# Cross-attention with one query transpose: maxima transposed by themselves and subtracted in PSUM

## The chip, the cores and the metric

One Trainium2 chip, the program on all 8 of its cores. Each core works on two of the 16 batch elements; the weights are the same on every core. The metric is the device time of the slowest core, in microseconds.

## What is computed

A layer of cross-attention and a feed-forward layer with a router, both with a residual:

```python
x = x + xattn(layernorm(x), ctx, ctx, Wc, bc)      # 16 heads in 4 groups, head dimension 16
x = x + ffn(layernorm(x), ...)                     # router over 128 experts, top 4, 8 bases, shared part

scores = einsum('bghsd,bgtd->bghst', qh, kh) / 4   # kh = vh = ctx, (16, 128, 64)
probs = softmax(scores, axis=-1)
out = einsum('bghst,bgtd->bghsd', probs, vh)       # then out @ Wc.T + bc
```

x is (16, 128, 256), the context (16, 128, 64), all float32. The feed-forward part multiplies the normalized rows with gate and up weights of 256x1024, with shared ones of 256x256, mixes the eight bases per token and comes down through 128x256 and 256x256.

## The kernel before, in words

Every engine has an order of its own, written out by hand as a list of calls; semaphores tie the lists together, and an engine never passes a call that waits. `n` is the batch element (0 or 1), `h` one of two halves of the heads, `v = 2h + p` one of four units of four heads (a unit has one PSUM bank of 128x512).

Loads: one SP queue, in order: x[0], context, Wc, x[1], bias, four gate and up pieces of 512 KB, router, shared weights, amplitudes, expert scale, down weights. Feed-forward weights are split in a high and a low fp32r part (`weight_hi`, `weight_lo`, L363 and L368 on GpSimd, L540 on ScalarE, L1040 on VectorE); GpSimd does low 0, high 1, low 1, high 2, low 2 in a row, then waits for the second layernorm's variance of element 0, and then does low 3.

Queries: the normalized rows are written in `q_parts` as blocks of 128 columns: for two groups, 16 columns each of high part, low part, high part again, and 16 columns of which one is kept for the maximum. The keys (`k_parts`) hold high, high, low, and a column of -1 in the place that meets the maximum. `transpose_q` turns four blocks of a half, `evacuate_qT` copies them to `qT`. `max_scores(n, v)` (L706) computes scores with queries on the partitions, and `maxima(n, v)` on VectorE (L1055) reduces them over the 128 context rows and writes the maxima into their columns of `q_parts`. `transpose_q_max(n, h)` (L720) turns the same four blocks again, now with the maxima in them, ScalarE copies the 128x512 result to `q_maxT` (L494, L499), and `scores(n, v)` (L735) computes the transposed scores from it, with the maxima subtracted by the column of -1. `exps(n, v)` (L505, the first unit L510 in two halves) takes the exponential from the bank. `values` (L754) multiplies with values and ones, `evacuate_values`, `transpose_values` (L762), `reciprocal` (L1060) and `divide` (L1065) give the attention rows, `transpose_attn` (L768) and `evacuate_attnT` (L520) turn them, and `project` (L785) adds their projection to the bank in which `seed_y` (L778) has put the transposed residual `xcb` (VectorE, `add_bias`, L1047). `y_full` (L529), `y_hi` (L524) and `y_lo` (L1088) make the operands of the feed-forward matmuls (L819); `transpose_x1` (L793) and `stats2_of` (L1096) start the second layernorm.

VectorE's order around this: `maxima(1, 2)`, `square_amplitudes` (L1193, which waits for amplitudes and expert scale), `reciprocal(0, 0)`, `add_powers`, `maxima(1, 3)`, `add_bias(0)`, `divide(0, 0)`, `add_bases_powers`, `reciprocal(0, 1)`, `divide(0, 1)`, `add_bias(1)`. It is the same after the change.

ScalarE's order around this: `exps(1, 0)`, `evacuate_q_max(1, 1)`, `evacuate_attnT(0, 0)`, `exps(1, 1)`, `evacuate_attnT(0, 1)`, `exps(1, 2)`, `exps(1, 3)`, `y_full(0)`, `y_hi(0)`, `evacuate_values(1, 0)`, `evacuate_values(1, 1)`.

TensorE's order is in the diff. `scores(n, v)` with v from 2 on writes the bank of unit v - 2, and so waits until its exponential is through: `pe.wait_ge(probs_done[n], 2 * v - 2)`, where each `exps` adds 2.

Of the kernel before, what the change touches and what calls it, by code (L numbers as in the profile page):

```python
# [24 lines left out]
F32R = mybir.dt.float32r  # L25
# [4 lines left out]
P = 128  # L30
# [3 lines left out]
DH = 16  # L34
# [10 lines left out]
def build(nc, x, ctx_in, wc, bc, w_router, w_gate, w_up, w_down, amplitudes, expert_scale,  # L45
# [20 lines left out]
    with ExitStack() as stack:  # L66
# [62 lines left out]
        q_maxT = two("q_maxT", [P, PAIRS, PER_GROUP, S], F32R)  # L129
# [52 lines left out]
        ps_qmax = bank[0]  # L182
# [30 lines left out]
        q_max_ps, q_max_done = sems("q_max_ps"), sems("q_max_done")  # L213
# [109 lines left out]
        def _(pool):  # L323
# [91 lines left out]

            rsqrt(0)
# [28 lines left out]
        def _(act):  # L445
# [46 lines left out]
            def evacuate_q_max(n, p):  # L492
                act.wait_ge(q_max_ps[n], p + 1)
                nc.scalar.activation(q_maxT[n][:, p, :, :].rearrange("r j s -> r (j s)"), ps_qmax[:, :],  # L494
                                     ACT.Copy).then_inc(q_max_done[n], 2)

            def evacuate_q_max_first(half):
                act.wait_ge(q_max_ps[0], 1)
                nc.scalar.activation(q_maxT[0][:, 0, 2 * half:2 * half + 2, :].rearrange("r j s -> r (j s)"),  # L499
                                     ps_qmax[:, 2 * S * half:2 * S * (half + 1)], ACT.Copy).then_inc(q_max_done[0], 1)  # L500
# [87 lines left out]
            round_constants()  # L588
            k_hi(1)
# [10 lines left out]
            evacuate_q_max_first(0)  # L600
            evacuate_q_max_first(1)
# [4 lines left out]
            evacuate_q_max(0, 1)  # L606
# [4 lines left out]
            evacuate_q_max(1, 0)  # L611
            evacuate_values(0, 1)
            exps(1, 0)
            evacuate_q_max(1, 1)
# [38 lines left out]
        def _(pe):  # L653
# [56 lines left out]
            def transpose_q_max(n, h):  # L710
                pe.wait_ge(max_done[n], 2 * h + 2)
                if h == 1:
                    pe.wait_ge(q_max_done[n], 2)
                elif n == 1:
                    pe.wait_ge(q_max_done[0], 4)
                else:
                    pe.wait_ge(kT_done[0], 1)
                for p in range(PAIRS):
                    for j in range(2):
                        t = nc.tensor.transpose(ps_qmax[:, (2 * p + j) * S:(2 * p + j + 1) * S].bitcast(F32R),  # L720
                                                q_block(n, h, p, j), ident_r[:, :])
                t.then_inc(q_max_ps[n], 1)

# [46 lines left out]
            def seed_y(n):  # L770

                pe.wait_ge(xcb_done, n + 1)
                if n == 0:
                    pe.wait_ge(qT_done[1][1], 2)
                else:
                    pe.wait_ge(q_max_done[1], 4)
# [591 lines left out]
```

## Time and profile before

| | us |
|---|---|
| three timed runs, median | 58.01 |
| lowest and highest | 57.66, 58.66 |
| profiled execution, span of the slowest core (core 1) | 55.9 |
| spans of the eight cores in it | 52.9 to 55.9 |

The profiled execution is shown by its spans only; the time of a run has what lies around the span in it as well, and between the median and this span lie 2.1 us. In core 1's profile TensorE is busy for 79% of the span, VectorE 68%, ScalarE 51% and GpSimd 50%. A row of a timeline gives start and duration in us from the span's start, the engine, the line of the kernel, the operation, what it writes and reads, and how many instructions are merged in it; in brackets the idle time of the engine ahead of it and who ended it.

### The profile page before, as it was taken

How to read it: one execution, taken by the hardware profiler on the slowest of the kernel's cores; microseconds unless marked ns; L12 is line 12 of the kernel's file. 1: busy time of each engine (PE TensorE's matmuls, PEld its weight loads, DVE VectorE, ACT ScalarE, POOL GpSimd, SP SyncE). 2: the span in 40 equal slices, each digit the busy share in tenths (PEclk: the TensorE clock that was granted, in tenths of full speed). 3: DMA queues.
4: the chain of work that ended last, by engine and by line, in shares of the span. 5: the costliest groups of instructions: out<-in, count | busy, mean ns of one | idle time of the engine just before them, and what ended most of it. 6: DMA issues, size and time to landing. Idle time of an engine off the chain costs nothing.

```text
span 55.9 us, 961 instructions; the slowest of 8 cores (52.9 to 55.9 us)
## 1 busy us (share of the span) xinstructions
PE 43.9 (79%) x273; PEld 34.7 (62%) x273; DVE 38.2 (68%) x131; ACT 28.8 (51%) x66; POOL 27.8 (50%) x35
## 2 busy tenths in 40 slices
PE   4995995830999980549999999449999999989900
PEld 3762882620894930349848898238887887879600
DVE  3974799984072399996027899899599988565020
ACT  4607673039966773319589962368531540861100
POOL 4034494325999999920000299944000196887000
PEclk9999999999855999995579999999999999999999
DMA  0586889889987300000000000000000000000211
GB/s 0 138 153 173 166 150 182 198 327 394 341 205 233 122 9 0 0 0 0 0 0 6 0 0 0 0 0 0 12 0 0 0 0 0 0 0 0 94 40 53
DMA packets 3876, 4.19 MB, mean 75 GB/s; under 512 B 800, under 2 KB 2848, under 8 KB 3872
## 3 DMA queue, kind: packets, MB, share of 16 engines
q1 hardware_dynamic: 3872, 4.14, 27.5%
q8 instruction: 2, 0.03, 0.2%
q14 instruction: 2, 0.02, 0.1%
HBM read 3.88 MB, written 0.26 MB: 74 GB/s over the span
## 4 chain that ended last, share of the span: by engine, by line
PE 37%; SPq 19%; DVE 19%; DMA 14%; issue 4%; ACT 1%; DVEq 0%; ACTq 0%
PE bank L819 19%; DMA escale<-in_L_ffn_expert_scale 14%; SPq L306 7%; DVE best L1122 4%; SPq L308 4%; DVE amp_sq L1193 3%; DVE xcb L1047 3%; PE bank L785 3%; PE bank L895 3%; PE bank L754 2%; SPq L309 2%; DVE w_lo L1040 2%; PE bank L735 2%; PE bank L900 2%; SPq L312 1%
## 5 line engine op out<-in xcount | busy, mean ns | idle before, releaser
L368 POOL TENSOR_TENSOR w_lo<-w_all,w_hi 128x1024 fp32r<-128x1024 f32 x4 | 10.3, 2566 | 1.9 <-ACT w_hi L540 1.7
L819 PE MATMUL bank<-w_hi,yT_hi 128*128 128x512 f32 (+1 forms) x22 | 9.1, 413 | 0.0
L1055 DVE TENSOR_REDUCE q_parts<-bank 128x4 fp32r<-128x512 f32 x8 | 5.4, 685 | 4.5 <-PE bank L706 4.5
L819 PE MATMUL bank<-w_hi,yT_lo 128*128 128x512 f32 (+1 forms) x22 | 8.2, 374 | 0.0
L819 PE MATMUL bank<-w_lo,yT_hi 128*128 128x512 f32 (+1 forms) x22 | 8.2, 374 | 0.0
L394 POOL TENSOR_TENSOR rstd<-var,neg_half 128x2 f32<-128x2 f32 x2 | 1.5, 754 | 9.1 <-DVE var L1104 9.1
L735 PE MATMUL bank<-q_maxT,kT 128*128 128x256 f32 x16 | 3.9, 366 | 2.2 <-ACT q_maxT L499 2.2
L1168 DVE SCALAR_TENSOR_TENSOR bases<-bank,coeff,gated 128x128 f32<-128x128 f32 x16 | 4.7, 344 | 0.8 <-PE bank L819 0.8
L735 PEld LDWEIGHTS bank<-q_maxT,kT 128*128 128x128 f32 x16 | 2.8, 234 | 3.6 <-ACT q_maxT L499 2.4
L540 ACT ACTIVATE w_hi<-w_all 128x1024 fp32r<-128x1024 f32 x3 | 3.2, 1055 | 3.2 <-DMA w_all<-in_L_ffn_w_gate 3.2
L819 PEld LDWEIGHTS bank<-w_hi,yT_lo 128*128 128x128 f32 x22 | 4.1, 188 | 0.8
L505 ACT ACTIVATE probs<-bank 128x512 f32<-128x512 f32 x7 | 4.1, 603 | 1.0 <-PE bank L735 0.9
L657 PE MATMUL bank<-const-bfloat16-1.0 128*128 128x256 bf16 x18 | 4.0, 415 | 0.8 <-PEq L1355 0.8
L819 PEld LDWEIGHTS bank<-w_hi,yT_hi 128*128 128x128 f32 x22 | 4.2, 192 | 0.5
L819 PEld LDWEIGHTS bank<-w_lo,yT_hi 128*128 128x128 f32 x22 | 4.2, 190 | 0.5
L720 PE MATMUL bank<-ident_r,q_parts 128*128 128x128 f32 x16 | 2.3, 273 | 2.5 <-DVE q_parts L1055 2.5
L706 PE MATMUL bank<-kT,qT 128*128 128x256 f32 x16 | 4.0, 342 | 0.0
L399 POOL TENSOR_TENSOR sum<-bases 128x512 f32<-128x512 f32 x1 | 1.3, 1294 | 5.5 <-DVE bases L1168 5.5
L570 ACT ACTIVATE tanh_g<-bank,rstd 128x512 f32<-128x512 f32 x4 | 2.7, 684 | 2.5 <-PE bank L819 2.4
L363 POOL TENSOR_TENSOR w_hi<-w_all,const-float32-1.0 128x1024 fp32r<-128x1024 f32 x2 | 3.8, 1896 | 0.0
L720 PEld LDWEIGHTS bank<-ident_r,q_parts 128*128 128x128 f32 x16 | 1.8, 154 | 3.0 <-DVE q_parts L1055 3.0
L657 PEld LDWEIGHTS bank<-const-bfloat16-1.0 128*128 128x128 bf16 x18 | 2.5, 142 | 1.8 <-issue 0.7
(140 smaller groups left out, 110.9 us busy)
## 6 DMA issues: line engine op xcount, KB each, us to landing
w_all<-in_L_ffn_w_gate SPq DMA_DIRECT2D x2, 512.0 KB, 10.0
w_all<-in_L_ffn_w_up SPq DMA_DIRECT2D x2, 512.0 KB, 11.3
rows<-in_x SPq DMA_DIRECT2D x2, 128.0 KB, 3.0
wc_sb<-in_L_xattn_Wc SPq DMA_DIRECT2D x1, 256.0 KB, 3.6
w_all<-in_L_ffn_shared_w_gate SPq DMA_DIRECT2D x1, 256.0 KB, 7.0
w_all<-in_L_ffn_shared_w_up SPq DMA_DIRECT2D x1, 256.0 KB, 9.1
down_sb<-in_L_ffn_shared_w_down SPq DMA_DIRECT2D x1, 256.0 KB, 7.0
out<-out_sb SPq DMA_DIRECT2D x2, 128.0 KB, 2.0
```

The costliest lines, as they stand in the source:

```text
L306: sp.dma_start(piece(w_all, i), src.rearrange("(c p) n -> p c n", p=P)[:, :, half * W:(half + 1) * W]).then_inc(w_loaded[i], 16)
L363: nc.gpsimd.tensor_tensor(piece(w_hi, i), piece(w_all, i), nc.const_aps.tensor(1.0, [P, KC, W], F32), ALU.mult).then_inc(w_hi_done[i], 1)
L368: nc.gpsimd.tensor_tensor(piece(w_lo, i), piece(w_all, i), f32(piece(w_hi, i)), ALU.subtract).then_inc(w_lo_done[i], 1)
L505: nc.scalar.activation(probs[n][v][:, :, :].rearrange("t x s -> t (x s)"), ps_score[v % 2][:, :], ACT.Exp, scale=SCORE_SCALE).then_inc(pro ...
L540: nc.scalar.activation(piece(w_hi, i), piece(w_all, i), ACT.Copy).then_inc(w_hi_done[i], 1)
L657: nc.tensor.matmul(dst[:, 0:W // 2], ones[:, 0:P], ones[:, 0:W // 2], start=True, stop=True)
L706: t = nc.tensor.matmul(ps_max[p][:, 2 * T * j:2 * T * (j + 1)], qT[n][:, h, 2 * p + j, :], kT[:, n, p, :, :].rearrange("r a t -> r (a t)") ...
L720: t = nc.tensor.transpose(ps_qmax[:, (2 * p + j) * S:(2 * p + j + 1) * S].bitcast(F32R), q_block(n, h, p, j), ident_r[:, :])
L735: t = nc.tensor.matmul(ps_score[p][:, 2 * S * a:2 * S * (a + 1)], kT[:, n, p, a, :], q_maxT[n][:, h, 2 * p:2 * p + 2, :].rearrange("r j s ...
L819: t = nc.tensor.matmul(ffn_bank(n, what, half)[:, 0:width], l[n][:, c, :], r[:, c, col:col + width], start=(c == 0 and i == 0), stop=(c == ...
L1055: nc.vector.tensor_reduce(places[:, p, :, :, 3 * DH], ps_max[p][:, :].rearrange("s (j a t) -> s j a t", a=2, t=T), AX.X, ALU.max).then_inc ...
L1168: nc.vector.scalar_tensor_tensor(out=bases[n][:, k, :], in0=src, scalar=coeff[n][:, k:k + 1], in1=gated[half][n][:, i * I:(i + 1) * I], op ...
```

## The change

The queries are turned once. `scores(n, v)` computes the raw transposed scores from `qT` as soon as it is there and leaves the bank open. The maxima go to small tiles `maxes[n][h]` of 128x132 columns, zero but for eight columns; `transpose_max(n, h)` turns them in two transposes (the second shifted by four columns, so that the groups of either head come to rows 0 to 3), ScalarE copies 128x256 to `max_rows`, and `subtract_max(n, v)` adds, for each group, the product of a column of minus the identity, broadcast to 128 columns, and these rows. The key's column of -1 becomes zero. GpSimd clears the four tiles at its start, ScalarE makes the negated columns of the identity.

```diff
+        maxes = [[sb(f"maxes{n}{h}", [P, P + GROUPS], F32R) for h in range(HALVES)] for n in range(B)]
+        max_rows = two("max_rows", [P, HALVES, 2, S], F32R)
+        minus_group = sb("minus_group", [P, GROUPS], F32R)
...
+            for n in range(B):
+                for h in range(HALVES):
+                    nc.gpsimd.memset(f32(maxes[n][h][:, :]), 0.0).then_inc(maxes_zeroed, 1)
             rsqrt(0)
...
+            def evacuate_max(n, h):
+                act.wait_ge(max_rows_ps[n], h + 1)
+                nc.scalar.activation(max_rows[n][:, h, :, :].rearrange("r j s -> r (j s)"),
+                                     ps_rows[:, 2 * S * h:2 * S * (h + 1)], ACT.Copy).then_inc(max_rows_done[n], 1)
...
             def scores(n, v):
 
                 h, p = divmod(v, PAIRS)
-                pe.wait_ge(q_max_done[n], v + 1)
+                pe.wait_ge(kT_done[n], 1)
+                pe.wait_ge(qT_done[h][n], 2)
                 if v >= 2:
                     pe.wait_ge(probs_done[n], 2 * v - 2)
...
                 for a in range(2):
-                    t = nc.tensor.matmul(ps_score[p][:, 2 * S * a:2 * S * (a + 1)], kT[:, n, p, a, :],
-                                         q_maxT[n][:, h, 2 * p:2 * p + 2, :].rearrange("r j s -> r (j s)"),
-                                         start=True, stop=True)
+                    nc.tensor.matmul(ps_score[p][:, 2 * S * a:2 * S * (a + 1)], kT[:, n, p, a, :],
+                                     qT[n][:, h, 2 * p:2 * p + 2, :].rearrange("r j s -> r (j s)"),
+                                     start=(a == 0), stop=False, skip_group_check=True)
+
+            def transpose_max(n, h):
+
+                pe.wait_ge(max_done[n], 2 * h + 2)
+                if n == 1:
+                    pe.wait_ge(max_rows_done[0], h + 1)
+                else:
+                    pe.wait_ge(kT_done[0], 1)
+                for j in range(2):
+                    at = ps_rows[:, 2 * S * h + S * j:2 * S * h + S * (j + 1)]
+                    t = nc.tensor.transpose(at.bitcast(F32R), maxes[n][h][:, GROUPS * j:GROUPS * j + P], ident_r[:, :])
+                t.then_inc(max_rows_ps[n], 1)
+
+            def subtract_max(n, v):
+
+                h, p = divmod(v, PAIRS)
+                pe.wait_ge(max_rows_done[n], h + 1)
+                pe.wait_ge(groups_made, 1)
+                for a in range(2):
+                    g = 2 * p + a
+                    t = nc.tensor.matmul(ps_score[p][:, 2 * S * a:2 * S * (a + 1)],
+                                         minus_group[:, g:g + 1].to_broadcast([P, T]),
+                                         max_rows[n][:, h, :, :].rearrange("r j s -> r (j s)"),
+                                         start=False, stop=(a == 1), skip_group_check=True)
                 t.then_inc(score_ps[n], 1)
...
             max_scores(0, 1)
-            transpose_projection()
-            transpose_q_max(0, 0)
-            max_scores(0, 2)
-            transpose_q(1, 0)
-            max_scores(0, 3)
             scores(0, 0)
             scores(0, 1)
+            transpose_projection()
+            transpose_max(0, 0)
+            max_scores(0, 2)
+            max_scores(0, 3)
+            transpose_q(1, 0)
+            subtract_max(0, 0)
+            subtract_max(0, 1)
             max_scores(1, 0)
-            transpose_q_max(0, 1)
             max_scores(1, 1)
             transpose_q(1, 1)
-            values(0, 0)
+            transpose_max(0, 1)
             scores(0, 2)
             scores(0, 3)
+            subtract_max(0, 2)
+            values(0, 0)
+            subtract_max(0, 3)
             max_scores(1, 2)
             transpose_values(0, 0)
-            transpose_q_max(1, 0)
             max_scores(1, 3)
+            transpose_max(1, 0)
+            scores(1, 0)
+            scores(1, 1)
+            subtract_max(1, 0)
             values(0, 1)
-            scores(1, 0)
-            transpose_q_max(1, 1)
+            subtract_max(1, 1)
             transpose_values(0, 1)
+            transpose_max(1, 1)
             seed_y(0)
             transpose_attn(0, 0)
-            scores(1, 1)
             scores(1, 2)
+            scores(1, 3)
             transpose_attn(0, 1)
             project(0, 0)
-            scores(1, 3)
+            subtract_max(1, 2)
             project(0, 1)
+            subtract_max(1, 3)
             values(1, 0)
             values(1, 1)
             seed_y(1)
...
+                dve.wait_ge(maxes_zeroed, 2 * B)
+                nc.vector.tensor_reduce(maxes[n][h][:, 0:2 * GROUPS].rearrange("s (j g) -> s j g", j=2)[:, :, 2 * p:2 * p + 2],
+                                        ps_max[p][:, :].rearrange("s (j a t) -> s j a t", a=2, t=T),
...
-                nc.vector.memset(f32(k_place(n, 3, 1)[:, :, 0, 0:1]), -1.0).then_inc(consts_made, 1)
+                nc.vector.memset(f32(k_place(n, 3, 1)[:, :, 0, :]), 0.0).then_inc(consts_made, 1)
```

On ScalarE `evacuate_max(n, h)` stands where `evacuate_q_max(n, h)` stood; the rest of its order is unchanged.

## Rows read from the trace of the kernel before

**Rows 1.** Cores: span of three cores and mean granted clock.
```profile
core 0: 55.7 us, clock 0.969
core 1: 55.9 us, clock 0.939
...
core 5: 54.5 us, clock 1.000
```

**Rows 2.** Chain that ended last, core 1: start, us, what.
```profile
19.84 1.91 DVE amp_sq L1193
...
25.68 0.21 PE bank L768
...
26.75 0.43 PE bank L735 x2
27.18 0.85 PE bank L785 x4
```

**Rows 3.** Timeline of core 1, GpSimd's weight splits and VectorE's two `xcb`.
```profile
19.82 1.90 POOL L363 TENSOR_TENSOR w_hi<-w_all,const-float32-1.0 128x1024 fp32r<-128x1024 f32 x1
21.80 2.35 POOL L368 TENSOR_TENSOR w_lo<-w_all,w_hi 128x1024 fp32r<-128x1024 f32 x1
...
22.47 1.96 DVE L1047 SCALAR_TENSOR_TENSOR xcb<-bias_bc,bias_mean,xc 128x256 f32<-128x256 f32 x1
...
25.05 0.47 DVE L1047 SCALAR_TENSOR_TENSOR xcb<-bias_bc,bias_mean,xc 128x256 f32<-128x256 f32 x1
```

**Rows 4.** Timeline of core 0, the same place.
```profile
21.14 0.69 DVE L1055 TENSOR_REDUCE q_parts<-bank 128x4 fp32r<-128x512 f32 x1 [1.04 <-PE bank L706]
...
22.78 2.36 POOL L368 TENSOR_TENSOR w_lo<-w_all,w_hi 128x1024 fp32r<-128x1024 f32 x1
...
23.45 1.97 DVE L1047 SCALAR_TENSOR_TENSOR xcb<-bias_bc,bias_mean,xc 128x256 f32<-128x256 f32 x1
```

**Rows 5.** Timeline of core 1 behind the projection, TensorE and VectorE.
```profile
27.96 1.35 PE L754 MATMUL bank<-probs,v_ones 128*32 128x256 f32 x16
...
29.00 0.43 DVE L1088 TENSOR_TENSOR yT_lo<-yT,yT_hi 128x256 fp32r<-128x256 f32 x1 [2.85 <-ACT yT_hi L524]
...
29.52 0.38 PE L793 MATMUL bank<-ident_f,yT 128*128 128x128 f32 x2
...
29.93 0.43 DVE L1096 BATCH_NORM_STATS2 stats<-bank 128x6 f32<-128x256 f32 x1 [0.32 <-PE bank L793]
```

**Rows 6.** Timeline of core 5 behind the wait.
```profile
24.81 0.72 PE L735 MATMUL bank<-q_maxT,kT 128*128 128x256 f32 x4
...
25.36 0.27 PE L768 MATMUL bank<-ident_f,attn 128*128 128x128 f32 x1
25.39 0.60 ACT L505 ACTIVATE probs<-bank 128x512 f32<-128x512 f32 x1
...
28.68 0.43 DVE L1096 BATCH_NORM_STATS2 stats<-bank 128x6 f32<-128x256 f32 x1
```

**Rows 7.** Timeline of core 1, GpSimd at the start.
```profile
0.73 0.20 POOL L324 MEMSET ident_f<- 128x128 f32 x1 [0.29 <-POOLq L1355]
...
3.77 0.59 POOL L333 TENSOR_TENSOR rstd<-var_eps,neg_half 128x1 f32<-128x1 f32 x1 [2.25 <-DVE var_eps L1005]
```

**Rows 8.** Timeline of core 1, ScalarE behind the wait.
```profile
25.07 0.28 ACT L520 ACTIVATE attnT<-bank 128x128 f32<-128x128 f32 x1 [1.23 <-PE bank L768]
25.37 0.60 ACT L505 ACTIVATE probs<-bank 128x512 f32<-128x512 f32 x1
...
27.28 0.60 ACT L505 ACTIVATE probs<-bank 128x512 f32<-128x512 f32 x1 [0.57 <-PE bank L735]
28.07 0.38 ACT L529 ACTIVATE yT<-bank 128x256 f32<-128x256 f32 x1 [0.20 <-PE bank L785]
28.49 0.42 ACT L524 ACTIVATE yT_hi<-yT 128x256 fp32r<-128x256 f32 x1
```

**Rows 9.** Page, core 1: granted TensorE clock in 40 slices, in tenths.
```profile
PEclk9999999999855999995579999999999999999999
```

More of the change, by code:

```diff
@@ L181, in build @@
         ps_k, ps_q, ps_max, ps_score = (bank[0], bank[6]), bank[1:3], bank[3:5], bank[5:7]
-        ps_qmax = bank[0]
+        ps_rows = bank[0]
         ps_w = bank[7]
@@ L490, in evacuate_qT, with negate_groups @@
                                      ACT.Copy).then_inc(qT_done[p][n], 2)
[L492 to L500, printed above, removed]
+            def negate_groups():
+                act.wait_ge(ident_made, 1)
+                nc.scalar.activation(minus_group[:, :], ident_f[:, 0:GROUPS], ACT.Copy, scale=-1.0).then_inc(groups_made, 1)
+            def evacuate_max(n, h):
+                act.wait_ge(max_rows_ps[n], h + 1)
+                nc.scalar.activation(max_rows[n][:, h, :, :].rearrange("r j s -> r (j s)"),
+                                     ps_rows[:, 2 * S * h:2 * S * (h + 1)], ACT.Copy).then_inc(max_rows_done[n], 1)
             def exps(n, v):
@@ L588, in _ @@
             round_constants()
+            negate_groups()
             k_hi(1)
@@ L599, in _ @@
             evacuate_wcT()
-            evacuate_q_max_first(0)
-            evacuate_q_max_first(1)
+            evacuate_max(0, 0)
             evacuate_qT(1, 0)
@@ L605, in _ @@
             exps(0, 1)
-            evacuate_q_max(0, 1)
+            evacuate_max(0, 1)
             evacuate_qT(1, 1)
@@ L610, in _ @@
             exps(0, 3)
-            evacuate_q_max(1, 0)
+            evacuate_max(1, 0)
             evacuate_values(0, 1)
             exps(1, 0)
-            evacuate_q_max(1, 1)
+            evacuate_max(1, 1)
             evacuate_attnT(0, 0)
@@ L708, in max_scores @@
                 t.then_inc(max_ps[n], 1)
[L710 to L722, printed above, removed]
             def scores(n, v):
                 h, p = divmod(v, PAIRS)
-                pe.wait_ge(q_max_done[n], v + 1)
+                pe.wait_ge(kT_done[n], 1)
+                pe.wait_ge(qT_done[h][n], 2)
                 if v >= 2:
@@ L775, in seed_y @@
                 else:
-                    pe.wait_ge(q_max_done[1], 4)
+                    pe.wait_ge(max_rows_done[1], HALVES)
                 for c in range(KC):
@@ L1053, in maxima @@
                 h, p = divmod(v, PAIRS)
-                places = q_parts[n][:, 4 * h:4 * h + 4, :, :].rearrange("s (j p) a r -> s p j a r", p=PAIRS)
-                nc.vector.tensor_reduce(places[:, p, :, :, 3 * DH], ps_max[p][:, :].rearrange("s (j a t) -> s j a t", a=2, t=T),
+                dve.wait_ge(maxes_zeroed, 2 * B)
+                nc.vector.tensor_reduce(maxes[n][h][:, 0:2 * GROUPS].rearrange("s (j g) -> s j g", j=2)[:, :, 2 * p:2 * p + 2],
+                                        ps_max[p][:, :].rearrange("s (j a t) -> s j a t", a=2, t=T),
                                         AX.X, ALU.max).then_inc(max_done[n], 1)
```

4 lines of the change are left out of this document (2 added, 2 removed).

## The prediction

> **What bounds the kernel now.** I read the first line of the page, then the cores, then the chain that ended last, then the timelines of single engines around the places that the chain names. The span is 55.9 us on core 1, and core 0 is only 0.2 us behind [rows 1], so two cores must get faster before the time falls, and one is enough to raise it. The runs shown have a median of 58.01 us, which is 2.1 us over this span; I take these 2.1 us as unchanged and work out the change of the span.
>
> The chain runs through the vector engine until 24.4 us. `square_amplitudes` waits for its load and starts at 19.84 [rows 2]; then comes `maxima(1, 3)`, then `add_bias(0)`, which writes `xcb`. The reader is to see that `xcb` starts at 22.47 and takes 1.96 us, and that it ends at 24.43, 0.28 us after GpSimd's `weight_lo(2)` (21.80 + 2.35 = 24.15) [rows 3]. On core 0 the same two end at 25.42 and 25.14, again 0.28 apart [rows 4]. So `xcb` is not late because of the attention work before it: it is held until GpSimd is through. The squares show the same: GpSimd's `weight_hi(2)` ends at 21.72, the squares at 21.75. TensorE stands idle ahead of `seed_y(0)`, which needs `xcb`. Whatever the change saves on scores and maxima of the first half of the attention is saved in front of this wait, and is lost there.
>
> The Trainium skill says why (page "SBUF — State Buffer", section "Who interferes with whom"): VectorE and GpSimd share a port pair under an exclusive lock, a VectorE instruction with two SBUF inputs contends with a GpSimd instruction that reads SBUF, and the one that issues later waits for the whole of the other. The trace agrees, with the 0.28 us on two cores. By that rule the four added GpSimd memsets, which only write, hold no VectorE instruction; were it otherwise, the start would lose up to the 0.8 us that they last.
>
> Behind the wait comes a tight stretch of TensorE and ScalarE (24.4 to 30 us), and then the feed-forward part, which I take as rigid: on core 1 from the start of `stats2_of(0)` to the end are 55.9 - 29.93 = 26.0 us, on core 5 54.5 - 28.68 = 25.8 us, though the two start 1.25 us apart [rows 1, 5, 6].
>
> **Before the wait.** Sixteen transposes of query blocks go, eight transposes of maxima and sixteen accumulating matmuls of 256 columns come. At the half clock two matmuls of 256 columns cost 0.43 us and a transpose 0.21 [rows 2]; that transpose is one in full fp32, and I take those in fp32r as between half as dear and as dear. So TensorE gets 16 x 0.215 = 3.4 us more and between 8 x 0.1 and 8 x 0.21 less: 1.7 to 2.6 us net at the half clock, about half of that at the full one. About half of it lies before `xcb`, where TensorE has idle time. The copies of maxima shrink (256 columns instead of 512), the eight reduces keep their 128x512 input and their 0.69 us [rows 4]. I take the sum before the wait as 0. Its bounds are -2.2 us (`xcb` goes ahead of GpSimd) and +1.0 us (VectorE is held twice), both among the rivals.
>
> The start: four memsets of 132 columns on GpSimd, by the row of 128 columns 4 x 0.20 = 0.8 us, inside 2.25 us in which it waits for `var_eps` [rows 7]. The constant of four columns on ScalarE costs no more than a 128x128 copy (0.28 [rows 8]) and lies before the queries exist; two memsets on VectorE grow from 4 to 64 columns, at most 2 x 0.20. Without their cover these are 0.3 us and 0.4 us. The `xcb` end hangs on GpSimd's chain of weight splits, begun near 13 us by a loaded weight, not on the start. Value 0, at most +0.4.
>
> **Behind the wait.** This is the part that decides. Before, the order is seed, `transpose_attn(0, 0)`, `scores(1, 1)`, `scores(1, 2)`, `transpose_attn(0, 1)`, `project(0, 0)`, `scores(1, 3)`, `project(0, 1)`. Now `scores(1, 1)` and its subtraction are done earlier, but that buys nothing, since on ScalarE `exps(1, 1)` stays queued behind `evacuate_attnT(0, 0)`, which ends at 25.35; `exps(1, 1)` runs from 25.37 to 25.97 as before [rows 8]. What moves is `scores(1, 3)`: it now stands directly behind `scores(1, 2)`, ahead of `transpose_attn(0, 1)` and `project(0, 0)`, and it needs the bank that `exps(1, 1)` is still reading (`probs_done[1]` at 4). TensorE is in order, so from about 25.4 to 26.0 it stands, and the attention transpose and the projection, which ran in that time, are now queued behind the waiting matmul. And at the other end `subtract_max(1, 3)` stands behind `project(0, 1)`, while `y_full(0)` on ScalarE stands behind `exps(1, 3)`, which needs that subtraction. Before, these two exponentials were over in time for the projection's result.
>
> The sum on core 1, all durations from [rows 2, 8]:
> `exps(1, 1)` ends 25.97; `scores(1, 3)` starts 0.05 later and takes 0.43: 26.45. Attention transpose 0.21: 26.66. `project(0, 0)` 0.85: 27.51. `subtract_max(1, 2)` 0.43: 27.94. `project(0, 1)` 0.85: 28.79. `subtract_max(1, 3)` 0.43: 29.22. `exps(1, 3)` starts 0.1 later and takes 0.60: 29.92, with `y_full(0)` following at about 29.85. Before it started at 28.07: 1.8 us later.
> Then `y_hi(0)` 0.42 behind (30.27 to 30.69), `y_lo(0)` 0.09 behind its end (30.78), and `stats2_of(0)` behind its 0.43 and the 0.2 of the mean: 31.4. By TensorE's side: from the start of `values(1, 0)` to `transpose_x1(0)` were 29.52 - 27.96 = 1.56 us; of them the first half of the values (0.65) is now over before `values(1, 1)` gets its probabilities at 29.97, so the transpose comes at 29.97 + 0.91 = 30.9 and `stats2_of(0)` 0.41 behind it: 31.3. `stats2_of(0)` was at 29.93 [rows 5]. So **+1.5 us**; about 0.3 of the 1.8 is given back, because `y_full(0)` was waiting for nobody before, since TensorE came to `transpose_x1(0)` 1.45 us behind its start.
>
> Core 5 had the full clock. There four matmuls took 25.36 - 24.81 = 0.55 us, so 0.27 for two; the projection of four I put at 0.55 too (estimate). `exps(1, 1)` ended 25.99: + 0.05 + 0.27 + 0.11 + 0.55 + 0.27 + 0.55 + 0.27 = 28.06, exps 0.1 + 0.60, `y_full(0)` 28.7, `stats2_of(0)` 1.5 behind, as on core 1: 30.2 against 28.68 [rows 6]. The same +1.5, so it doesn't hang on the clock.
>
> Sum: 0 + 1.5 on every core: span 57.4, time 58.01 + 1.5 = **59.5 us**. The forecast's own range, with the start's +0.4 and 0.4 either way for the terms of the sum: 59.0 to 60.1.
>
> **Rivals.**
> *VectorE is held twice.* `maxima(1, 2)` on core 0 ends at 21.83, and `weight_lo(2)` starts at 22.78 [rows 4]: the squares come in between with 0.95 us to spare. Ahead of `max_scores(1, 2)` TensorE now has two subtractions besides, 2 x 0.43 = 0.86 at the half clock, and a wait for the copied maxima. If the squares miss the gap, they end with GpSimd at 25.2, the last maxima take 0.69 and `xcb`, then free, 0.47 as the second one [rows 3]: 26.4, 1.0 us later than 25.42. Time 59.5 + 1.0 = 60.5. For it: the two numbers are close, and one core is enough. Against: core 0 is the slow one only by its late loads, and its clock need not be half.
> *`xcb` goes ahead (the other side).* Should `maxima(1, 3)` be over before 21.80, `xcb` comes in ahead of `weight_lo(2)` and ends about 22.2, 2.2 us earlier; the time is 58.01 + 1.5 - 2.2 = 57.3. It decides where the squares start before `weight_hi(2)` (19.84, against 19.82) [rows 2, 3]. Against: it must come so on cores 0 and 1 both, and the load's landing is not changed.
> *The clock comes back.* Core 1's granted clock falls to 0.5 (1.2 GHz) in slices 18 and 19 [rows 9], just behind the idle time ahead of the seed. From `exps(1, 1)` to `stats2_of(0)` it takes 4.56 us, core 5, with a clock of 1.000 throughout, 3.29 [rows 1, 5, 6, 8]. TensorE has more to do now ahead of the seed; if the clock stays full, core 1 gets 1.3 us back, and core 0 sets the end: 55.7 + 1.5 = 57.2, time 59.3. It softens the loss and can't turn it, as core 0 is too near.
> *The stall isn't there.* If the bank's wait is short and the stretch absorbs the moved matmuls, nothing is left: 58.0. Against: the queue orders are in the diff and no engine can pass them.
>
> **Chances.** Forecast 0.58 (59.5), held twice 0.13 (60.5), clock 0.12 (59.3), no stall 0.12 (58.0), `xcb` ahead 0.05 (57.3). The range goes from 58.0 to 60.9: it leaves out `xcb` ahead, part of no stall, and held twice with the start's 0.4 on top. About 2% is what a measurement here can tell from no change: 56.85 and 59.17. Slower by more: 0.85 of the forecast, all of held twice, half of the clock: 0.49 + 0.13 + 0.06 = 0.68. Faster by more: 0.04, nearly all of the last case with a little more saved. Within: 0.28.
>
> **What would show it.** Right: on TensorE an idle time before `scores(1, 3)` released by `exps(1, 1)`, ScalarE idle between `exps(1, 1)` and `exps(1, 2)`, `y_full(0)` 2.7 us behind the end of `exps(1, 1)` at the full clock and 3.9 at the half (2.1 on core 1 before), `xcb` still 0.28 behind GpSimd, and 26 us from `stats2_of(0)` to the end. Wrong: `xcb` ending at another distance from `weight_lo(2)`, squares that end with `weight_lo(2)` instead of `weight_hi(2)`, or a tail that shrinks.

## The result and the profile after

| | before | after |
|---|---|---|
| median of the runs, us | 58.03 (4 runs) | 60.95 (4 runs) |
| lowest and highest, us | 57.66, 58.66 | 60.54, 61.17 |
| ratio after / before, 95% interval | | 1.054 (1.045 to 1.063) |
| slowest core's span, profiled execution, us | 55.9 | 58.5 |
| slowest core's span, median over runs, us | 56.2 (29 runs) | 58.2 (4 runs) |
| a run's own time less that span, us | 1.73 to 1.83 (every run of before) | 2.50 to 2.87 |

The change costs 2.9 us; 59.5 was forecast, with a range up to 60.9. Two thirds of the loss lie inside the span and 0.9 us lie outside it. (In some executions the cores of one die show a lower clock and the run is some per cent longer; the ratios leave such runs out, the medians and ranges don't.)

The cores of after; those of before are in [rows 1]:

```profile
core 0: 58.2 us, clock 0.912
...
core 3: 58.5 us, clock 0.971
...
core 5: 58.0 us, clock 0.912
```

Timeline of core 3 of after, VectorE's and GpSimd's rows of the place where `xcb` is held; of before [rows 3, 4] answer to them.

```profile
15.60 3.62 DVE L1046 SCALAR_TENSOR_TENSOR q_parts<-xc,rstd,q_parts 128x64 fp32r<-128x64 f32 x2
...
23.48 0.69 DVE L1079 TENSOR_REDUCE maxes<-bank 128x4 fp32r<-128x512 f32 x1 [2.65 <-PE bank L711]
24.09 1.84 DVE L1218 TENSOR_TENSOR amp_sq<-amp 128x16 f32<-128x16 f32 x1
...
26.05 0.68 DVE L1079 TENSOR_REDUCE maxes<-bank 128x4 fp32r<-128x512 f32 x1
26.65 0.48 DVE L1071 SCALAR_TENSOR_TENSOR xcb<-bias_bc,bias_mean,xc 128x256 f32<-128x256 f32 x1
...
23.52 2.38 POOL L371 TENSOR_TENSOR w_lo<-w_all,w_hi 128x1024 fp32r<-128x1024 f32 x1
```

`maxima(1, 2)` starts at 23.48, when GpSimd is about to begin `weight_lo(2)`. The squares of 16 columns, which follow, last 1.84 us and end at 25.93, with GpSimd (25.90); the last maxima run only then, and `xcb` ends at 27.13, 1.23 us behind `weight_lo(2)` instead of 0.28. It is so on six cores (1, 2, 3, 4, 6 and 7), with 1.22 or 1.23. On cores 0 and 5 the distance is still 0.27 and 0.29.

Why the maxima come so late stands in the chain that ended last, core 3 (start, us, what):

```profile
16.40 2.92 issue
19.32 0.52 PE bank L698 x4
19.84 0.17 PE bank L740 x2
20.00 0.74 PE bank L727 x4
20.75 0.53 PE bank L750 x2
21.27 1.01 PE bank L770 x8
22.29 0.73 PE bank L750 x2
23.02 0.44 PE bank L711 x2
23.48 0.69 DVE maxes L1079
24.17 1.76 DVE amp_sq L1218
```

TensorE idles for 2.92 us ahead of `transpose_q(1, 1)` (L698). That call waits for the low parts of its queries, which VectorE finishes at 19.22 (the row of 3.62 us above: two instructions of 64 columns held beside GpSimd's weight splits). What was ready before stands behind it in TensorE's list: transposed maxima (L740), two scores (L727), two subtractions (L750) and values (L770), 3.2 us in all, and only then come the scores that `maxima(1, 2)` needs (L711). From `transpose_q(1, 1)` to `maxima(1, 2)` are 4.16 us here. On core 0 of before TensorE idled almost as long, but from there to the maxima at 21.14 [rows 4] were only 2.56:

```profile
18.58 0.51 PE L693 MATMUL bank<-ident_r,q_parts 128*128 128x128 f32 x4 [2.51 <-issue]
```

The cores of after bear it out. On the six that were held twice TensorE idled 2.69 to 2.92 us ahead of `transpose_q(1, 1)`; on cores 0 and 5, which escaped, it did not idle there, and the call came at 16.34 and 15.15.

Behind the wait, the same chain:

```profile
27.94 0.60 ACT probs L510
28.54 0.14 issue
28.67 0.47 PE bank L727 x2
29.15 0.11 PE bank L784
29.26 0.45 PE bank L801 x4
29.70 0.23 PE bank L750 x2
29.94 0.44 PE bank L801 x4
30.38 0.25 PE bank L750 x2
30.72 0.61 ACT probs L510
```

This is the predicted stall step by step: `exps(1, 1)`, then `scores(1, 3)` which waited for it, attention transpose, projection, subtraction, projection, subtraction, and the last exponential. `y_full(0)` starts at 31.21, 2.67 us behind the end of `exps(1, 1)`; 2.7 were forecast at the full clock. Where the clock is half it is more. ScalarE on core 0, to be read against [rows 8]:

```profile
26.12 0.59 ACT L510 ACTIVATE probs<-bank 128x512 f32<-128x512 f32 x1
...
29.21 0.60 ACT L510 ACTIVATE probs<-bank 128x512 f32<-128x512 f32 x1 [1.06 <-PE bank L750]
30.49 0.60 ACT L510 ACTIVATE probs<-bank 128x512 f32<-128x512 f32 x1 [0.68 <-PE bank L750]
30.99 0.38 ACT L534 ACTIVATE yT<-bank 128x256 f32<-128x256 f32 x1
```

From the end of `xcb` to the second statistics were 4.22 to 4.27 us at the full clock and 5.50 to 5.81 at the half (cores 1 and 7); now they are 5.54 to 5.96 and 7.52 to 7.80. So cores 0 and 5, which escaped the second hold, are as slow as the others: over 25 to 29 us their granted clock was 0.50, that of the six others 1.00.

The sum closes on two cores of one clock. Core 0 of before: `weight_lo(2)` ends at 25.14, `xcb` 0.28 behind, statistics 4.22 behind, tail 26.06: 55.70. Core 3 of after: 25.90 + 1.23 + 5.54 + 25.83 = 58.50. The differences are 0.76 (the weight split came later; it differs by up to 2.6 us between the cores of one execution of before, 22.58 to 25.14, so this part can't be put down to the change), 0.95 (held twice), 1.32 (the stretch behind) and -0.23.

### The profile page after: what moved, and what is told of

Same layout as the page of the kernel before. It is cut to its first block, busy times and chain, and to the rows that moved or that the text cites. A ratio compares the mean times of both kernels' runs of the same rounds, so it can differ in the third digit from the quotient of the medians.

```text
span 58.5 us, 995 instructions; the slowest of 8 cores (55.9 to 58.5 us)
## 1 busy us (share of the span) xinstructions
PE 46.4 (79%) x281; PEld 36.8 (63%) x281; DVE 39.4 (67%) x131; ACT 27.6 (47%) x66; POOL 28.4 (49%) x39
## 4 chain that ended last, share of the span: by engine, by line
PE 63%; DVE 16%; issue 13%; ACT 3%; ACTq 0%; DVEq 0%
PE bank L835 18%; PE bank L662 7%; PE bank L711 5%; PE bank L750 4%; PE bank L727 4%; PE bank L669 3%; DVE best L1147 3%; PE bank L698 3%; DVE amp_sq L1218 3%; PE bank L770 3%; PE bank L911 3%; DVE maxes L1079 2%; ACT probs L510 2%; DVE w_lo L1064 2%; PE bank L686 2%
## 5 line engine op out<-in xcount | busy, mean ns | idle before, releaser
L1079 DVE TENSOR_REDUCE maxes<-bank 128x4 fp32r<-128x512 f32 x8 | 5.2, 680 | 3.0 <-PE bank L711 3.0
L1046 DVE SCALAR_TENSOR_TENSOR q_parts<-xc,rstd,q_parts 128x64 fp32r<-128x64 f32 x6 | 4.8, 840 | 0.0
L698 PE MATMUL bank<-ident_r,q_parts 128*128 128x128 f32 x16 | 2.2, 290 | 2.9 <-issue 2.9
L750 PE MATMUL bank<-max_rows,minus_group 128*128 128x256 f32 x16 | 4.2, 360 | 0.0
L727 PE MATMUL bank<-qT,kT 128*128 128x256 f32 x16 | 3.6, 348 | 0.7 <-ACT probs L510 0.7
L669 PE MATMUL bank<-wc_sb,average 128*128 128x256 f32 x4 | 2.0, 667 | 2.6 <-issue 2.6
L711 PE MATMUL bank<-kT,qT 128*128 128x256 f32 x16 | 3.7, 355 | 0.2 <-issue 0.2
L698 PEld LDWEIGHTS bank<-ident_r,q_parts 128*128 128x128 f32 x16 | 1.9, 162 | 3.2 <-issue 3.1
```

Of the source, the lines that this page charges most:

```text
L698: t = nc.tensor.transpose(ps_q[h][:, (2 * p + j) * S:(2 * p + j + 1) * S].bitcast(F32R), q_block(n, h, p, j), ident_r[:, :])
L711: t = nc.tensor.matmul(ps_max[p][:, 2 * T * j:2 * T * (j + 1)], qT[n][:, h, 2 * p + j, :], kT[:, n, p, :, :].rearrange("r a t -> r (a t)") ...
L727: nc.tensor.matmul(ps_score[p][:, 2 * S * a:2 * S * (a + 1)], kT[:, n, p, a, :], qT[n][:, h, 2 * p:2 * p + 2, :].rearrange("r j s -> r (j ...
L750: t = nc.tensor.matmul(ps_score[p][:, 2 * S * a:2 * S * (a + 1)], minus_group[:, g:g + 1].to_broadcast([P, T]), max_rows[n][:, h, :, :].re ...
L1046: nc.vector.scalar_tensor_tensor(out=q_place(n, h, 1)[:, :, j], in0=half_of(xc[n], h)[:, :, j], scalar=rstd[n][:, 0:1], in1=f32(q_place(n, ...
L1079: nc.vector.tensor_reduce(maxes[n][h][:, 0:2 * GROUPS].rearrange("s (j g) -> s j g", j=2)[:, :, 2 * p:2 * p + 2], ps_max[p][:, :].rearrang ...
```

## The experiments

"Slowest span" is the median over the runs of the slowest core's span, "outside" the run's own time less that span, over all runs. The numbers of the comparison kernel of the same batch stand in brackets.

| run | what | median us | ratio (interval) | slowest span | outside |
|---|---|---|---|---|---|
| after | | 60.95 | 1.054 (1.045 to 1.063) | 58.2 | 2.50 to 2.87 |
| e1 | after, order behind the seed put back | 59.25 (57.57) | 1.027 (1.020 to 1.034) | 56.55 (55.8) | 2.55 to 3.10 |
| e2 | after, squares later | 60.27 (57.57) | 1.044 (1.036 to 1.052) | 57.55 | 2.53 to 3.09 |
| e3 | e1 and e2 | 59.25 (57.57) | 1.028 (1.022 to 1.034) | 56.3 | 2.53 to 3.14 |
| e4 | after, ready work ahead of the wait | 61.04 (57.57) | 1.051 (1.040 to 1.061) | 58.15 | 2.50 to 3.06 |
| e5 | e1 and e4 | 59.54 (57.80) | 1.020 (1.011 to 1.029) | 56.45 (56.0) | 2.52 to 3.13 |
| e6 | e4, TensorE's idle time filled | 59.98 (57.80) | 1.040 (1.033 to 1.047) | 57.4 | 2.50 to 3.03 |
| e7 | before, the start's additions | 58.72 (57.80) | 1.020 (1.013 to 1.028) | 56.3 (56.0) | 2.38 to 2.51 |
| e8 | before, squares later | 57.31 (57.80) | | 55.5 (56.0) | 1.73 to 1.81 |
| e9 | before, unchanged | 57.62 (57.97) | 0.990 (0.983 to 0.997) | 55.85 (56.2) | 1.73 to 1.83 |
| e10 | before, four GpSimd memsets | 59.03 (57.97) | 1.014 (1.005 to 1.022) | 56.0 (56.2) | 2.57 to 3.14 |
| e11 | before, the ScalarE negation | 58.01 (57.97) | 0.991 (0.985 to 0.997) | 56.2 | 1.73 to 1.82 |
| e12 | before, two wider VectorE memsets | 57.93 (57.97) | 0.997 (0.992 to 1.002) | 56.15 | 1.73 to 1.80 |
| e13 | before, one GpSimd memset | 58.14 (58.38) | | 56.0 (56.6) | 2.10 to 2.17 |
| e14 | before, four memsets at the end | 58.00 (58.38) | | 55.8 | 2.19 to 2.22 |
| e15 | e5, zeroed by ScalarE | 58.72 (58.38) | 1.023 (0.997 to 1.050) | 56.55 (56.6) | 2.14 to 2.20 |
| e16 | e15, idle time filled | 58.30 (58.38) | 1.018 (1.003 to 1.034) | 56.15 | 2.09 to 2.20 |
| e17 | before, the tiles, not used | 57.94 (57.37) | 1.011 (1.003 to 1.018) | 56.2 (55.55) | 1.73 to 1.74 |
| e18 | before, squares later, idle time filled | 57.90 (57.37) | | 56.1 (55.55) | 1.76 to 1.83 |

**How fine a ratio can be read.** e9 is the kernel before itself and comes out at 0.990; e17 has not one instruction more and comes out at 1.011. So a difference of 1% is not read from one batch, even where its interval excludes it. The profile of e9 shows something else: on its slowest core (core 4, 56.3 us) `xcb` ends 1.23 us behind `weight_lo(2)`. So the unchanged kernel is held twice now and then. In nine profiled executions with its order on TensorE and VectorE (before, e7, e9 to e14, e17) it was one core each in e9, e10 and e11, each time the slowest; in after it was six of eight.

> The kernel before, unchanged, to have its own time beside its span: in the profiled executions with the change's start in them the time is 2.5 to 3.1 us over the slowest core's span, in one without it 1.7. Theory (the start's additions cost outside the span that the profile shows): 1.7 to 2.1 us here, ratio 1.00. Rival (the part around the span varies by itself from run to run): it lies anywhere up to 3 us.

The theory at the outset: the order behind the seed (first), VectorE held twice (second). The rival to the second was the late TensorE queue costing by itself, or not at all.

**The order behind the seed (e1).**

```diff
             scores(1, 2)
-            scores(1, 3)
+            subtract_max(1, 2)
             transpose_attn(0, 1)
             project(0, 0)
-            subtract_max(1, 2)
-            project(0, 1)
+            scores(1, 3)
             subtract_max(1, 3)
+            project(0, 1)
```

> The changed kernel with only the order on TensorE behind the residual's seed put back: scores(1, 2) and its subtraction, the attention transpose, project(0, 0), then scores(1, 3) with its subtraction, then project(0, 1). Theory (two independent losses: 1.5 us from this order, 1.0 to 1.4 us because VectorE is held by GpSimd twice on most cores): the time falls from 60.95 by 1.5 to 59.4; the distance from the end of exps(1, 1) to the start of y_full(0) falls to 2.1 us or less at the half clock, and xcb still ends more than 1 us behind weight_lo(2) on most cores. Rival (what costs is the work itself, the added subtractions on TensorE): the time stays above 60.4, since every added matmul is still there.

The span falls from 58.2 to 56.55 us, 1.65 us; as a distance from the comparison kernel of the same batch it falls from 2.0 (58.2 less 56.2) to 0.75 us, 1.25 us. From the end of `xcb` to `y_full(0)` are 2.84 to 3.01 us on all cores, against 4.08 to 6.04 in after. Core 2 of this run, ScalarE:

```profile
27.57 0.59 ACT L510 ACTIVATE probs<-bank 128x512 f32<-128x512 f32 x1
28.04 0.28 ACT L525 ACTIVATE attnT<-bank 128x128 f32<-128x128 f32 x1
28.20 0.62 ACT L510 ACTIVATE probs<-bank 128x512 f32<-128x512 f32 x1
29.11 0.60 ACT L510 ACTIVATE probs<-bank 128x512 f32<-128x512 f32 x1 [0.29 <-PE bank L750]
29.60 0.38 ACT L534 ACTIVATE yT<-bank 128x256 f32<-128x256 f32 x1
```

The second exponential follows the first without an idle time. Six cores still had `xcb` 1.22 or 1.23 us behind `weight_lo(2)`, so the order behind the seed doesn't make the second hold.

**Held twice: the squares out of the way (e2, e3).** `square_amplitudes`, and what hangs on it, moves behind `divide(0, 0)` on VectorE; e3 has e1's order too.

```diff
-            square_amplitudes()
             reciprocal(0, 0)
-            add_powers()
             maxima(1, 3)
             add_bias(0)
             divide(0, 0)
+            square_amplitudes()
+            reciprocal(0, 1)
+            add_powers()
-            add_bases_powers()
-            reciprocal(0, 1)
             divide(0, 1)
+            add_bases_powers()
```

> The changed kernel with square_amplitudes and what follows it moved behind add_bias(0) and divide(0, 0) on VectorE; TensorE's order is the changed one. Theory: xcb is held by weight_lo(2) at most once and ends 0.28 us behind it on every core, which takes 1.0 us off: 59.9. Rival (the lateness of maxima(1, 2) is what costs, not the second hold): xcb still ends 1 us behind weight_lo(2), time 60.9. Second rival: the squares also held VectorE ahead of maxima(1, 3) in the kernel before, so xcb can now come in ahead of weight_lo(2) on some cores and more than 1.0 is gained, 58.5 or so.

> Both edits, the order behind the seed and the squares moved behind add_bias(0). Theory: the two losses add, 1.5 + 1.0 are given back and the time is 58.4, within 1% of the kernel before, although every matmul that the change added is still there. Rival (the added work costs): 59.5 or more.

In e2 `xcb` ends 0.27 to 0.29 us behind `weight_lo(2)` on seven cores and 2.2 us ahead of it on core 0, and yet the median of the span falls by 0.65 us only (58.2 to 57.55), where 1.0 was expected; the ratio falls by 0.01, no more than e9 is off by itself. The chain of core 5 shows where the rest went (its `xcb` ended at 24.50):

```profile
24.23 0.61 PE bank L770 x8
24.86 0.39 ACT valuesT L521
...
25.30 0.44 PE bank L778 x2
25.74 0.14 PE bank L740 x2
25.90 0.38 ACT max_rows L504
...
26.43 0.60 ACT probs L510
```

What comes last are now the values of the first element's second half (L770, L521), and behind them TensorE's transposes of values and of the last maxima (L778, L740). They hang on the same late list of TensorE, and `exps(1, 1)` at 26.43 waits for them. With e1's order nothing is left of the gain (e3 against e1: 1.028 and 1.027). That the losses add up was my theory, and it fell.

**The ready work ahead of the wait (e4, e5).**

```diff
-            transpose_q(1, 1)
             transpose_max(0, 1)
             scores(0, 2)
             scores(0, 3)
             subtract_max(0, 2)
-            values(0, 0)
             subtract_max(0, 3)
+            transpose_q(1, 1)
+            values(0, 0)
```

> The changed kernel with transpose_max(0, 1), scores(0, 2), scores(0, 3) and their two subtractions put ahead of transpose_q(1, 1), where TensorE stands idle for some 3 us until VectorE's held q_lo(1, 1) is over; VectorE's order and the order behind the seed are the changed ones. Theory (the second hold comes from max_scores(1, 2) being queued behind this work): maxima(1, 2) comes 1 us or more earlier, the squares end with weight_hi(2) again, xcb ends 0.28 us behind weight_lo(2) on most cores, time 59.9. Rival (maxima(1, 2) is late for another cause, loads or clock): it stays late and the time stays at 60.9.

> The changed kernel with the order behind the seed put back and, besides, the second half's scores and subtractions put ahead of transpose_q(1, 1); VectorE's order is the changed one. Theory (late queue on TensorE ahead of the seed and the order behind it are the two losses; the work itself is free): xcb ends 0.28 us behind weight_lo(2), exps(1, 1) starts within 1 us of it, and y_full(0) follows xcb's end by 2.8 us at the full clock. But with its work done early TensorE stands idle ahead of the seed, and I expect the half clock in the stretch behind it on most cores, so that y_full(0) is 3.6 to 4.2 us behind xcb: ratio to the kernel before 1.010 to 1.020, better than either edit with the squares moved (1.027 and 1.028). Rival (the added matmuls cost by themselves): 1.027 or more.

In e4 the maxima (`maxima(1, 2)`) come at 18.7 to 20.2 us, the squares end with `weight_hi(2)`, `xcb` is 0.27 to 0.29 us behind on all eight cores: so the second hold does come from the order of TensorE's list. The time doesn't move: 1.051 against 1.054. What came instead is in the windows of TensorE's rows from 25 to 29 us, core 2 and core 7:

```profile
core 2: us, PE busy (x) PEld busy (x) DVE busy (x) ACT busy (x) POOL busy (x), PEclk, DMA share, GB/s
...
25.00:29.00 4.00, 3.12 (x32) 2.09 (x31) 0.89 (x5) 2.65 (x7) 0.00 (x0) 1.00 0.00 0
...
core 7: us, PE busy (x) PEld busy (x) DVE busy (x) ACT busy (x) POOL busy (x), PEclk, DMA share, GB/s
...
25.00:29.00 4.00, 3.48 (x16) 3.21 (x17) 1.46 (x9) 1.04 (x3) 0.00 (x0) 0.50 0.00 0
```

The last number but two is the granted clock: 1.00 (2.4 GHz) and 0.50 (1.2 GHz), with 32 matmuls in the one window and 16 in the other. Core 7 had stood idle ahead of the seed, and the clock fell within that time (1.00 from 23 to 24 us, 0.69 from 24 to 25):

```profile
23.00 0.36 PE L740 MATMUL bank<-ident_r,maxes 128*128 128x128 f32 x2
24.87 0.69 PE L794 MATMUL bank<-ident_f,xcb 128*128 128x128 f32 x2 [1.51 <-DVE xcb L1071]
```

The idle time doesn't decide alone. Core 2, which kept the clock, had the same:

```profile
24.25 0.44 PE L794 MATMUL bank<-ident_f,xcb 128*128 128x128 f32 x2 [1.51 <-DVE xcb L1071]
```

Seven of eight cores fell, five of them to 0.50 to 0.63 over the window and cores 3 and 5, with 0.63 and 0.65 us of idle time ahead of the seed, to 0.71 and 0.75. They have 5.4 to 6.0 us from `xcb` to `y_full(0)`; core 2 has 4.09. In after the six cores that were held twice had 1.00 in this window: their late TensorE work runs close up to the seed, with no idle time on core 3:

```profile
26.79 0.36 PE bank L740 x2
...
27.18 0.44 PE bank L794 x2
```

The one loss had covered the other.

e5, with e1's order besides, has its slowest span at 56.45 us, level with e1's 56.55. One core was held twice. The half clock that I expected on most cores came on two (4 and 6: 0.66 and 0.64), which have 4.09 and 4.23 us from `xcb` to `y_full(0)`, the other six 2.84 or 2.85. Its ratio of 1.020 lies in the expected range, but can't be told from e1's 1.027.

**The idle time filled (e6).** e4 with `keep_warm(12, bank[3])`, twelve bf16 matmuls of 256 columns into a free bank, ahead of `seed_y(0)`.

> The kernel with the work ahead of transpose_q(1, 1) and the changed order behind the seed (ratio 1.0505 as measured), with 12 idle bf16 matmuls of 256 columns, results unused, between transpose_max(1, 1) and seed_y(0). Theory (there the earlier work gained 1 us and lost it again to the half clock in the stretch behind the seed): the granted clock stays at 1.00 there, y_full(0) comes 4.1 us behind xcb instead of 5.4 to 6.0, and the ratio falls to 1.025 to 1.030. Rival (the clock is not the cause, another wait is): the clock may be full, but y_full(0) stays over 5 us behind xcb and the ratio stays at 1.05.

Row of the same window, core 7:

```profile
core 7: us, PE busy (x) PEld busy (x) DVE busy (x) ACT busy (x) POOL busy (x), PEclk, DMA share, GB/s
...
25.00:29.00 4.00, 3.13 (x29) 2.52 (x28) 1.79 (x10) 1.91 (x5) 0.00 (x0) 1.00 0.00 0
```

The clock is 1.00 in this window on all cores, and `xcb` to `y_full(0)` 4.09 to 4.57 us. The span falls from 58.15 to 57.4, 0.75 us. The ratio of 1.040 misses the expected 1.025 to 1.030, and its interval overlaps that of e4; why not more came back no run shows.

**The start (e7, e10, e11, e12).** e7 puts into the kernel before all that the change adds at its start: the four memsets, the negation, the wider memsets, VectorE's wait. e10 to e12 take one each. e10 (VectorE's wait, which it has too, isn't shown):

```diff
+        maxes = [[sb(f"maxes{n}{h}", [P, P + GROUPS], F32R) for h in range(HALVES)] for n in range(B)]
...
+            for n in range(B):
+                for h in range(HALVES):
+                    nc.gpsimd.memset(f32(maxes[n][h][:, :]), 0.0).then_inc(maxes_zeroed, 1)
             rsqrt(0)
```

> The kernel before with the change's work at the start alone: four memsets of 132 columns on GpSimd, the negated columns of the identity on ScalarE, the two wider memsets (60 more columns) and the wait of the maxima for them on VectorE. Nothing else is changed. Theory: hidden, ratio 1.000 within 0.5%. Rival (the start delays the first statistics, 0.2 to 0.4 us): ratio 1.004 to 1.007, and the first batch normalization statistics start that much later.

> The kernel before with the four memsets of 132 columns on GpSimd, their four tiles and VectorE's wait for them, nothing else. The whole start cost 2.0%. Theory (the memsets on GpSimd carry it): ratio 1.015 to 1.020, and the time is 2.5 us or more over the span. Rival (another part of the start carries it): 1.000 to 1.005.

> The kernel before with the negated columns of the identity made on ScalarE, nothing else. Theory (the memsets carry the cost of the start): ratio 1.000 to 1.005. Rival (this activation carries it, by moving ScalarE's first work): 1.015 to 1.020.

> The kernel before with two more memsets of 60 columns on VectorE ahead of the first statistics, nothing else. Theory: the statistics start 0.1 us later, ratio 1.000 to 1.003. Rival (these 0.1 us shift what follows by more): 1.01 or more.

e7 has a ratio of 1.020, e10 1.014, and in both the span is level with that of before (56.3 against 56.0, and 56.0 against 56.2). The loss is outside: 2.38 to 2.51 and 2.57 to 3.14 us against 1.73 to 1.83, with no overlap. The negation and the wider memsets leave it as it was. In the span the memsets are what was forecast, an event in GpSimd's idle time (e10, core 6):

```profile
1.46 0.65 POOL L420 MEMSET maxes<- 128x132 f32 x4
4.00 0.60 POOL L335 TENSOR_TENSOR rstd<-var_eps,neg_half 128x1 f32<-128x1 f32 x1 [1.89 <-DVE var_eps L1010]
```

**What about the memsets costs time (e13, e14, e17).** e13 has one memset of 528 columns instead of four of 132, at the same place; e14 has the four behind GpSimd's last work, and VectorE doesn't wait for them; e17 declares tiles and semaphore and uses neither.

> The kernel before with one GpSimd memset of 528 columns where the change has four of 132; nothing reads the tile. Four memsets alone took the part of the run's own time that lies outside the slowest span from 1.73 to 1.82 us (four kernels without them) to 2.57 us. If the number of GpSimd memsets (the first of them took 1.46 us) makes it, that part is about 2.0 us here and the ratio within 1.00 +- 0.01. If it is the columns written, or that GpSimd has memsets at all there, it stays at 2.5 or more, with a ratio of 1.01 to 1.02.

> The kernel before with the four GpSimd memsets behind the last work of GpSimd's list, where nobody waits for them. If the cost hangs on their place at the start (their time there is paid outside the span), the part outside the slowest span is 1.7 to 1.8 us and the ratio 1.00. If the mere presence of the four instructions costs it (more code to bring in, for instance), it is 2.5 or more wherever they stand, and the ratio 1.01 to 1.02.

> The kernel before with the change's four tiles of 132 columns and the semaphore declared, and no instruction that uses them. The part of a run's own time outside its slowest span was 1.73 to 1.83 us in every run without the tiles and 2.09 to 2.22 us with them wherever and however they were zeroed (one GpSimd memset, four at the end, four ScalarE copies); four GpSimd memsets at the start made it 2.4 to 3.1 us. If the tiles as such (their place in the memory) make the 0.4 us, it is 2.1 to 2.2 us here. If the instructions that fill them do, it is 1.73 to 1.83 us.

Outside the span: 2.10 to 2.17, 2.19 to 2.22 and 1.73 to 1.74 us. (The 1.46 us that e13's expectation gives for the first memset is its start; each of the four lasted 0.21 us in e10.) So the tiles cost nothing; one memset at the start costs 0.36 us and four at the end 0.43, neither of which any theory had said; four at the start cost 0.7 (e7) to 1.2 (e10), by the medians. Four ScalarE copies in their stead (e15) cost 0.4. These runs show that it is the instructions and not the tiles, that one memset of the same columns costs less than four (e13, e10), and that the time lies where no row of the profile is. Whether the place counts is open, for e14 leaves out VectorE's wait as well. They don't show the mechanism. A rule by count fails: e11 and e12 have one and two instructions more and cost nothing, and e7, with all that e10 adds and more, costs less than e10.

**All parts at once (e15, e16).** e15 is e5 with the four tiles zeroed by ScalarE copies of a constant; e16 adds e6's twelve matmuls.

```diff
-                    nc.gpsimd.memset(f32(maxes[n][h][:, :]), 0.0).then_inc(maxes_zeroed, 1)
...
+                    nc.scalar.activation(maxes[n][h][:, :], nc.const_aps.tensor(0.0, [P, P + GROUPS], F32),
+                                         ACT.Copy).then_inc(maxes_zeroed, 1)
```

> The kernel after with the order behind the seed put back and the work ahead of the wait (as in the run of those two), and the four tiles zeroed by ScalarE copies of a constant instead of GpSimd memsets. That run had a ratio of 1.020 with 3.05 us outside the span. If the memsets cost what they did alone, the part outside the span falls to about 1.8 us and the ratio to 1.00 to 1.01. If the change loses its time elsewhere, it stays at 1.02. Four copies of about 0.25 us on ScalarE ahead of the second k splits could cost up to 1 us if ScalarE is not idle there: then the span itself is longer, seen in the first projections.

> As the run before it, with twelve idle bf16 matmuls ahead of the seed. They held the granted clock at 1.00 on every core in the one run that had them. So: no half clock behind the seed, projection at 2.8 to 2.9 us behind the end of xcb on all eight cores, and a ratio of 0.99 to 1.00, 0.4 to 0.8 us under the kernel without them. If the clock is no longer what binds the slowest core, the two are the same.

The median comes to 58.72 and 58.30 us, against 58.38 of the kernel before beside them; the ratios, 1.023 and 1.018, have wide intervals, and 1.0 is just inside the first and just outside the second. The spans are level with before (56.55 and 56.15 against 56.6), the 0.4 us outside remain. So by the medians the parts found account for the loss; by the ratio of e16 about 1 us is left, of which the part outside explains 0.4, and the rest is open. The expected ratios, 1.00 to 1.01 and 0.99 to 1.00, were not reached. Not all parts are gone in e16: two of its cores were still held twice. No gain of the new way of computing shows.

**Better than both (e8, e18).** e2's edit in the kernel before, without and with the twelve matmuls.

> The kernel before with the squares and what follows them moved behind add_bias(0) and divide(0, 0) on VectorE. Theory (in the kernel before the squares were held ahead of maxima(1, 3), and without them xcb can come in ahead of weight_lo(2)): xcb ends up to 2.2 us earlier on cores whose maxima(1, 3) is over before weight_lo(2) starts, but transpose_max's counterpart and the exponentials of unit (1, 0) are then what is late; ratio 0.98 to 1.00. Rival (xcb is bound by weight_lo(2) on all cores anyway): 1.000.

> The kernel before with the squares behind the first divisions and twelve idle bf16 matmuls ahead of the seed. The squares alone gave 57.31 beside 57.80 us: xcb ended 2.2 us ahead of GpSimd's third weight_lo on three cores and behind it on the others. The matmuls took the half clock away in both kernels that had them. If the half clock behind the seed (5.5 to 5.8 us from xcb to the second statistics, 4.2 at full clock) still sets the slowest core, the ratio is 0.97 to 0.98 (1.0 to 1.5 us). If GpSimd's weight_lo binds the slowest core at full clock, it is 0.99 to 1.00.

In e8 three cores have `xcb` 2.2 us ahead of GpSimd; core 5, with a span of 51.9 us:

```profile
19.31 0.95 DVE L1047 SCALAR_TENSOR_TENSOR xcb<-bias_bc,bias_mean,xc 128x256 f32<-128x256 f32 x1
...
20.05 2.42 POOL L368 TENSOR_TENSOR w_lo<-w_all,w_hi 128x1024 fp32r<-128x1024 f32 x1
```

The other five don't get there, and the slowest sets the time: 57.31 against 57.80, inside what e9 shows as noise. e18 is 57.90 against 57.37: three cores again ahead, where the attention is then late (4.36 us to `y_full(0)`), and no gain. No version that is surely faster than the kernel before was found.

## Why the prediction missed

By its own steps:

- *"The runs shown have a median of 58.01 us, which is 2.1 us over this span; I take these 2.1 us as unchanged."* This failed, and with it the start at 0, at most +0.4. The 2.1 us were the median less the span of another execution; a run's own part outside was 1.73 to 1.83. It grew by 0.9 us in after and by 0.7 and 1.2 with the start's edits alone (e7, e10). Inside the span no cost of the start shows, as forecast.
- *"I take the sum before the wait as 0"*, with held twice as a rival at +1.0 and a chance of 0.13. This step failed: on six of eight cores the term was the rival's. Its place and price were right (0.95 us on core 3). I had compared a gap of 0.95 us with two subtractions of 0.86, and had left out of the sum what else was queued: `transpose_q(1, 1)` and its wait for VectorE's held low parts, which now stood ahead of the transposed maxima, scores and values as well. Where a core escaped, the half clock took as much. Nor do the two losses inside the span simply add (e3, e4).
- *Behind the wait +1.5.* Confirmed: e1 takes back 1.25 to 1.65 us of the span. On the full clock the term is 1.32 to 1.74 us (5.54 to 5.96 less 4.22) and `y_full(0)` comes 2.67 us behind `exps(1, 1)`, 2.7 forecast. *"So it doesn't hang on the clock"* failed: at the half clock the stretch grew by 1.7 to 2.3 us, and `y_full(0)` came 4.28 us behind on core 0, not 3.9.
- *The tail is rigid.* Confirmed: 25.6 to 26.1 us from `stats2_of(0)` to the end in every kernel here.
- *`xcb` ahead* came in after on no core; *the clock comes back* on the six cores that were held twice, which paid for it there; *the stall isn't there* is excluded by e1.

The Trainium skill (page "SBUF — State Buffer", section "Who interferes with whom") says that a VectorE instruction with two SBUF inputs contends with a GpSimd instruction that reads SBUF, and that the later one waits for the whole of the other. The trace of after agrees: squares of 16 columns last 1.84 us and end with GpSimd's split; they last 0.16 us on seven cores of e2, where GpSimd has ended. Both distances are such holds: `xcb` itself is held (0.28), or the squares are and `xcb` follows after the last maxima (1.23). The section also says that which engine issues first decides who blocks. In e8, core 5, `xcb` starts at 19.31, ahead of `weight_lo(2)` at 20.05, and is over while that runs.

## What to carry over

When an in-order engine's list is rearranged, add up all that stands between a call that waits and the next call that another engine needs, not only what the change adds. Look at what covers an idle time before removing it: work that came late had also kept TensorE's clock here. And compare a run's own time with its slowest span before and after: a cost can lie where no row of the profile is.

## What was not expected of the hardware

- Four GpSimd memsets of 132 columns, 0.65 us in an idle engine, made runs 0.7 to 1.2 us longer outside the profiled span (2.38 to 3.14 against 1.73 to 1.83 us); one memset 0.36 us, four at the end of the list 0.43 us. The cause is open.
- The granted clock fell to 0.50 at the end of an idle time of 1.5 us of TensorE (core 7 of e4, core 0 of after), but stayed at 1.00 through the same 1.5 us on core 2 of e4. Where twelve idle matmuls filled the time (e6) it was 1.00 on all eight cores from 25 to 29 us.
- Two instructions of 64 columns each took 3.62 us together on VectorE beside GpSimd's weight splits (core 3 of after), and TensorE idled for 2.92 us until they were through.
